# Graph attention on one core: five of 16 score steps added by VectorE instead of six, eleven written by ScalarE

### What is the reference?

```python
h = jnp.maximum(_layernorm(x, axis=-1), 0.0)
# _L0_gnn_ref(h, adj, a):
x_tan = _logmap0(x)
wh1 = x_tan @ a[:D]
wh2 = x_tan @ a[D:]
e = jax.nn.leaky_relu(wh1 + wh2.T, ALPHA)            # ALPHA = 0.2
scores = jnp.where(adj > 0, e, NEG_INF)
attention = jax.nn.softmax(scores, axis=1)
x_tan_prime = attention @ x_tan
return _proj(_expmap0(x_tan_prime))
# result: x + _L0_gnn_ref(h, adj, a)
```

### What was edited?

In each group of 16 steps VectorE adds the scores of steps 1, 4, 7, 10 and 13 (1 from PSUM, the others on transposed offsets) instead of 0, 3, 5, 8, 11 and 13. ScalarE writes the scores of the other eleven. What VectorE does between its steps is laid on five slots instead of six: slot 2 has two row maxima, scaling and the statistics come one slot earlier, and so do the pieces that finish the block before. TensorE asks for the diagonal and for the masks of a group at its first two steps, since the d step with its longer lead comes first.

```diff
@@ -55,8 +55,8 @@
     QRING = 6
-    D_OF_16 = (0, 3)
-    T_OF_16 = (5, 8, 11, 13)
+    D_OF_16 = (1,)
+    T_OF_16 = (4, 7, 10, 13)
     V_OF_16 = D_OF_16 + T_OF_16
@@ -762,15 +762,15 @@
             def finish(b, k, slot):
 
-                if (k, slot) == (0, 1):
+                if (k, slot) == (0, 0):
                     fin_sums(b, 0)
                     fin_sums(b, 1)
-                if (k, slot) == (0, 2):
+                if (k, slot) == (0, 1):
                     fin_den(b)
-                if (k, slot) in ((1, 0), (1, 1)):
-                    fin_squares(b, slot)
-                if (k, slot) in ((1, 2), (1, 3)):
-                    fin_seed(b, slot - 2)
+                if (k, slot) in ((0, 4), (1, 0)):
+                    fin_squares(b, k)
+                if (k, slot) in ((1, 1), (1, 2)):
+                    fin_seed(b, slot - 1)
                 if (k, slot) == (2, 4):
                     fin_norm(b)
@@ -801,12 +801,11 @@
                         if slot == 2:
                             next_max(item + 2)
-                        if slot == 3:
                             next_max(item + 3)
-                        if slot == 4 and k < NQ - 1:
+                        if slot == 3 and k < NQ - 1:
                             scale(b * NQ + k + 1)
                             make_mask(item + 4)
-                        if slot == 4 and k == NQ - 1:
+                        if slot == 3 and k == NQ - 1:
                             if b + 1 < NB:
                                 row_stats(b + 1, 0)
                                 row_stats(b + 1, 1)
@@ -815,7 +814,7 @@
                             scale(b * NQ + k + 1)
-                        if slot == 5:
+                        if slot == 4:
                             next_max(item + 4)
@@ -919,9 +918,9 @@
                 b, q, c = g // ST, g // SQ, tile_of(g) * P
-                if g % ST == 0:
+                if g % ST in (0, 1):
                     pe.wait_ge(diag_ok, b + 1)
-                if g % SQ == 0:
+                if g % SQ in (0, 1):
                     wait_mask(pe, R * q + R - 1)
                 if not is_d(g):
                     pe.wait_ge(score_ok, a_upto(g + 1))
```

### Where does the old version spend its time?

How to read it: one execution, slowest core, us unless ns; L and a number is a source line. 1 busy time by engine, 2 the same in 40 slices (tenths; PEclk the granted TensorE clock), 3 DMA queues, 4 the chain that set the end, 5 groups by cost and what they waited for, 6 DMA issues and landing times.

```text
span 1234.1 us, 30638 instructions
## 1 busy us (share of the span) xinstructions
PE 1190.6 (96%) x11669; PEld 1174.0 (95%) x11669; DVE 1124.3 (91%) x1842; ACT 1130.0 (92%) x2036; POOL 305.3 (25%) x495
## 2 busy tenths in 40 slices
PE   6878999999999999999999999999999999999996
PEld 6878999999999999999999999999999999999996
DVE  7799999998999999999989899999999999998523
ACT  7698999998999999999989999999999989999995
POOL 3200104222142314214131322314232421413010
PEclk9999999999999999999999999999999999999998
DMA  9954888888979898788989889897989878886321
GB/s 231 213 119 87 142 159 158 165 167 153 175 150 162 150 176 175 144 162 159 165 150 175 155 159 161 159 176 152 166 149 178 167 143 167 157 173 123 52 45 26
DMA packets 198034, 186.55 MB, mean 151 GB/s; under 512 B 138432, under 2 KB 163072, under 8 KB 197888
## 3 DMA queue, kind: packets, MB, share of 16 engines
q0 software_dynamic: 44784, 138.17, 59.3%
q1 hardware_dynamic: 153104, 46.44, 21.2%
HBM read 281.02 MB, written 4.23 MB: 231 GB/s over the span
## 4 chain that ended last, share of the span: by engine, by line
PE 76%; DVE 9%; issue 7%; POOL 4%; ACT 2%; DMA 2%; SPq 0%; DVEq 0%; ACTq 0%; POOLq 0%
PE acc L948 61%; PE mb L933 12%; DVE junk L636 2%; PE acc L887 2%; DVE sc L646 2%; DMA mt<-sc 1%; DVE t_sb L709 1%; DVE s_sb L546 1%; POOL s_sb L369 1%; ACT p_sb L444 1%; POOL fs L379 1%; PE mb L881 1%; POOL fs L378 1%; ACT mb L431 1%; POOL fs L380 1%
## 5 line engine op out<-in xcount | busy, mean ns | idle before, releaser
L948 PE MATMUL acc<-v,p_sb 128*128 128x129 f32 x8192 | 1026.2, 278 | 2.1 <-ACT p_sb L444 1.0
L948 PEld LDWEIGHTS acc<-v,p_sb 128*128 128x128 f32 x8192 | 954.9, 192 | 4.0 <-issue 2.5
L636 DVE CUSTOM_DVE_ANT_0 junk<-s_sb,brow 128x2048 bf16<-128x2048 bf16 x248 | 568.6, 2293 | 0.0
L444 ACT ACTIVATE p_sb<-mb,pbias 128x512 f32<-128x512 f32 x640 | 428.1, 677 | 20.9 <-PE mb L933 18.4
L431 ACT ACTIVATE mb<-a8row,rbias 128x512 f32<-128x512 f32 x640 | 435.7, 681 | 0.0
L444 ACT ACTIVATE p_sb<-t_sb,bias 128x512 f32<-128x512 f32 x384 | 276.1, 719 | 51.8 <-DVE t_sb L709 45.3
L369 POOL DMA_DIRECT2D s_sb<-in_adj_dram x256 | 157.1, 636 | 672.2 <-PE mb L933 376.9
L933 PE MATMUL mb<-diag,s_sb 128*128 128x128 bf16 x3072 | 255.3, 219 | 9.9 <-ACT p_sb L444 4.8
L933 PEld LDWEIGHTS mb<-diag,s_sb 128*128 128x128 bf16 x3072 | 212.9, 98 | 20.8 <-ACT p_sb L444 9.8
L709 DVE SCALAR_TENSOR_TENSOR t_sb<-a8row,nb,mt 128x512 f32<-128x512 f32 x256 | 192.8, 754 | 7.2 <-ACT p_sb L444 7.1
L546 DVE TENSOR_SCALAR s_sb<-s_sb 128x4096 bf16<-128x4096 bf16 x124 | 153.5, 1239 | 0.6 <-DMA s_sb<-in_adj_dram 0.6
(11 more groups left out here) (119 smaller groups left out, 380.1 us busy)
## 6 DMA issues: line engine op xcount, KB each, us to landing
s_sb<-in_adj_dram POOLq DMA_DIRECT2D x256, 512.0 KB, 8.8
v<-in_x_dram SPq DMA_DIRECT2D x8, 512.0 KB, 7.2
a8row<-a_rows_dram SPq DMA_DIRECT2D x16, 256.0 KB, 3.5
ob<-in_x_dram POOLq DMA_DIRECT2D x15, 256.0 KB, 5.6
out_dram<-ob SPq DMA_DIRECT2D x15, 256.0 KB, 2.5
mt<-sc SPq DMA_TRANSPOSE x64, 4.8
xb<-in_x_dram SPq DMA_DIRECT2D x1, 256.0 KB, 3.3
out_dram<-ob SPq DMA_DIRECT2D x2, 128.0 KB, 1.8
```

Source lines behind the costliest of these rows:

```text
L444: nc.scalar.activation(p_sb[:, g % 4, :], source, ACT.Exp, bias=offset).then_inc(exp_ok, 1)
L636: V.tensor_tensor_reduce(product, mask_at(item // R, r), brow[:, k * QW:(k + 1) * QW], 1.0, -1.0, ALU.mult, ALU.max, pm[:, r, k:k + 1]).th ...
L948: last = T.matmul(acc[:, c:c + DV], p_sb[:, g % 4, r * P:(r + 1) * P], v[:, col_of(g), :], start=(j == 0 and r % 2 == 0), stop=True, skip_ ...
```

### How long did it take before?

| | before |
|---|---|
| time, median of 3 runs | 1232.87 us (1232.54 to 1234.51) |
| the profiled execution's own time | 1235.94 us |
| its span | 1234.1 us |
| TensorE matmul busy | 1190.6 us, 96% |
| TensorE weight load busy | 1174.0 us, 95% |
| VectorE busy | 1124.3 us, 91% |
| ScalarE busy | 1130.0 us, 92% |
| GpSimd busy | 305.3 us, 25% |
| granted clock of TensorE, mean | 0.997 |

### What did the forecast say?

TensorE was taken to bound the kernel where the change acts. A loss of 1.2 us a block instead of 0.8, 6 us in 15 blocks, plus 1 us at the start, gave 1239 us, range 1225 to 1252.

### What happened to the run time?

New time over old: 1.0174, so slower.

| | before | after |
|---|---|---|
| time, median of 3 runs | 1232.87 us (1232.54 to 1234.51) | 1255.33 us (1255.11 to 1255.50) |
| span of the profiled execution | 1234.1 us | 1253.2 us |
| first sums of a finished block begin | 169.3 us | 171.4 us |

The changed kernel is slower: ratio 1.0174, 95% interval 1.0157 to 1.0191. The forecast was 1239 us, range 1225 to 1252: the direction was right, but the time lies above the range, and the loss of 22.5 us is 3.7 times the forecast 6.1 us. The mean granted clock of TensorE was 0.996, 0.997 before, so the clock is not the reason.

The account below looks back on a forecast made before the run.

Parts of the forecast that it names:

- ScalarE's wait for VectorE's results: Between 300 and 1100 us: ScalarE's idle time waiting for what VectorE makes, 33 us in 800, should mostly go.
- ScalarE stays under TensorE: In each group: one more write costs ScalarE some 0.56 us in 17.6, taking it to about 97% busy, still under TensorE.
- The lateness of step 4: At the block's border: from the end of the products, step 4's exponential is ready at 5.0 us, wanted at about 4.6.
- the loss of a block, 1.2 us: At each block's border: a loss of 1.2 us a block instead of 0.8, 6 us in 15 blocks.
- ScalarE would lose its lead and meet the squares: After the border: ScalarE loses its lead, has 1.2 us a block to regain it, and meets the squares at steps 9 to 12.
- The start: At the start of the run: step 4 waits for the first transpose, costing 1 us.
- The other side, 1225 us: At the border: VectorE and ScalarE have enough lead, the 0.8 us a block shrink to 0.3, and the time is 1225 us.

### Why the direction was right and the size wrong

**The main cause, outright.** The change put the four sums of the finished block behind VectorE's first step of a block, and they need the last products of that block. VectorE came there early, stood 4.4 us at 668.7 to 673.1 us, and had the row maximum and the add of step 4 still behind it. With nothing but the sums (and the reciprocal that follows them) moved one step of VectorE later, the same kernel, with the same eleven writes of ScalarE, took 1230.3 us instead of 1255.3, 0.23% less than the kernel before the change. The other way round, moving nothing but these one step earlier in the kernel before took it from 1232.5 to 1265.3 us. With the sums left at their step but put behind its row maximum, VectorE waited 1.4 to 2.2 us instead of 3.2 to 4.5, and eight blocks in a row took 69.63 us; the times of that kernel scatter from 1226.4 to 1250.1 us and decide nothing.

**Why a wait of an engine with idle time can cost.** VectorE took its work in the order of its program: the add of step 4 stood behind sums that could not begin. Its own input was there sooner: the transpose with its offsets landed at 672.8 us (issued at 665.2, 7.6 us), and the add began at 676.39. The Trainium skill, "PSUM — Partial Sum Buffer", section "Engine vs sequencer instructions", says that the queues of VectorE and ScalarE are strict FIFO; the trace agrees, 4.41 us idle at the sums with the add directly behind the maximum that follows. The 0.75 us a group that VectorE was given brought no lead past that place: it stood 3.2 to 4.5 us there at every border. The forecast expected ScalarE's wait for VectorE's results, 33 us between 300 and 1100 us, mostly to go. It was 35.1 us, in 22 waits instead of 36, two at each border; with the sums one step later it all but went, 0.7 us between 171 and 1150 us.

**ScalarE stays under TensorE, as forecast.** The forecast put ScalarE at about 97% with eleven writes. Where TensorE ran without a stall, in the kernel with the sums moved, ScalarE was busy 97.7% and TensorE 100.0% of 100 us. The cheaper step mix does what it should: quarters two to four of each block ran at 17.41 us, TensorE's own pace, in the changed kernel. The kernel before averaged 70.46 us a block, and four quarters at TensorE's own pace are 69.63.

**The lateness of step 4 was seen rightly.** The forecast let the sums begin when the last products end, and had the exponential of step 4 ready 5.0 us later and wanted at 4.6. It ended at 677.89 us, 4.75 us after the sums began, and the product of step 4 began at 677.95; eight products of 115 ns after 676.56 it would have been 677.48, 4.34 us after the sums began.

**The step that failed: the loss of a block, 1.2 us.** It was forecast as 1.2 us of stalls in place of 0.8, and measured as 2.04 in place of 0.83. The late step 4 is paid three times over. Step 4's product starts 0.5 us late. Then ScalarE, which stood 2.67 us with its later writes behind that exponential, brings the scores for the next masks late; together 1.1 us. Then VectorE, which from the sums on works with hardly a gap, goes from the add of step 4 through a mask, the add of step 7 and two maxima, and has the add of step 10 done at 684.3 us, when ScalarE has waited 0.52 us for it: 0.84 us more. Moving one of the two maxima behind step 10 took 0.63 us of that away and the time to 1245.1 us, and left the 1.1 us as they were. About 0.2 us stayed there, with the squares where they were. How much of the 0.84 us the squares add was not tested: one of the four, 0.39 us in the chain of waits, stands between the exponential of step 10 and that of step 11, for which the next masks waited. Over 14 blocks the difference of the forecast is 5.6 us and the measured one 17.0 us. The forecast said that ScalarE would lose its lead and meet the squares; it did not follow VectorE's order to the next add that came late, step 10, where the change had put two maxima ahead of it.

**The start.** Forecast 1 us, because step 4 of the first block waits for the first transpose. The wait is there, 3.25 us of VectorE, and the first sums come 2.1 us later than before. Not all of it is that wait: with one of the two maxima moved behind step 10 the same wait stood there and they came 1.2 us later.

**The other side, 1225 us, was near.** It was said to come about if VectorE and ScalarE had enough lead at the border. VectorE came 4.4 us early, but a lead that ends in a wait for TensorE is lost, and ScalarE's did not last: it waited 2.67 us. With the sums one step later the times were 1228 to 1232 us.

**What stays open.** With the sums moved one step later, the blocks without disturbance run at 69.63 us and some others at 70 to 71.6 us, with waits of VectorE for transposes; beside the one of 3.3 us at the start, which the changed kernel has too, 12 such waits, 13.5 us in all, against none in the changed kernel. Transposes landed in 5.6 us in the median there and in 5.0 us in the changed kernel. With the maximum ahead of the sums the median rose from 4.8 to 7.4 us within the run, and the blocks grew with it. That transposes collide with the loads of the adjacency is a guess; it was not tested, and neither was the cause of the larger scatter of that kernel.

### What carries over to other kernels?

When work is redistributed over the slots of an engine that runs in order, look at each piece that waits for another engine, ask when its input exists, and put it where the engine arrives after that. Here the early place cost 25 us with five adds of VectorE in a group (1255.3 against 1230.3) and 33 us with six (1265.3 against 1232.5), so it was the place and not the relief of the engine. Then follow the order from the wait to every later result that someone needs, not only to the first: here the same 4 us of standing cost 1.1 us at step 4 and 0.84 us at step 10. If the piece can't move, put independent work ahead of it, inside the wait; the row maximum put there shortened the wait to 1.4 to 2.2 us.

### What did the runs show that was not expected?

TensorE's busy share hides stalls. In the block from 672.44 to 744.11 us of the changed kernel it was busy 70.60 us, which leaves 1.07 us idle, while starts of products show 2.04 us lost, 2.8%. A product's record lasts 279 ns in the mean and the next usually begins 115 ns later, so a gap looks shorter than the delay: the product at 677.95 began 0.47 us late, and the row shows 0.27 us idle. A pair of products can also be shown longer than others (2.21 us at 684.08 instead of 2.00). The Trainium skill, "Perfetto Trace Analysis", section "Tensor Engine Instruction (MATMUL, LD_WEIGHTS)", says that the end of a TensorE instruction is estimated and not observed. This trace can't show the true ends; the 0.27 against 0.47 us are a reason to measure by starts.

The changed kernel is also very regular: but for the last, its blocks took 71.67 or 71.68 us each, and its three times lay within 0.4 us. With the sums one step later it is faster and less regular, with blocks of 69.5 to 71.6 us. A stall at every border does not make a kernel regular by itself: with six adds and the sums at the early place it stalled at every border, and its blocks took 72.2 to 73.5 us.
